# Ten scatters of token rows move behind the sends of their half bodies in a mixture-of-experts stage

### What does this kernel compute?

```python
x = x + s * g                       # end of layer 0
xn = _layernorm(x)
s = linear_attention(xn)            # layer 1, per block of 128 tokens in the kernel's tiling
router_logits = xn @ wg.T
topk_w, topk_idx = top_k(softmax(router_logits), 2)
h1 = einsum('th,eih->tei', xn, w1); h3 = einsum('th,eih->tei', xn, w3)
y = einsum('tei,ehi->teh', silu(h1) * h3, w2)
out = einsum('te,teh->th', expert_w, y)
x = x + s * silu(out)
```

### What was edited?

In the loop over the first five bodies the scatter of a half body is put behind the call of `send`. `len(later)` is 10 and `EARLY` is 5, so that each of the ten half bodies has one scatter, before and after. Nothing else is changed; both orders have the same instructions.

```diff
             for b in range(EARLY):
                 for i in range(2):
                     n = 2 * b + i
+                    send(b, i)
                     scatter_rows(pool, m, later[n * len(later) // (2 * EARLY):(n + 1) * len(later) // (2 * EARLY)], m.rows_scattered)
-                    send(b, i)
             with pool.Fori(EARLY, BODIES - 1) as b:
                 for i in range(2):
                     send(b, i)
```

### What does the profiler show before the change?

The page is one execution under the profiler, slowest core; times in us unless marked ns, Lnnn a source line. Parts: engine busy times, 40 slices in busy tenths (PEclk is TensorE's granted clock), DMA queues, the critical chain, the costliest instruction groups (busy, mean ns, idle before and its releaser), DMA issues. The chain is left out here.

```text
span 790.5 us, 15056 instructions
## 1 busy us (share of the span) xinstructions
PE 640.4 (81%) x4547; PEld 350.3 (44%) x4548; DVE 566.0 (72%) x1455; ACT 492.6 (62%) x860; POOL 334.5 (42%) x490
## 2 busy tenths in 40 slices
PE   4576667999999999999999868877444998999760
PEld 3455452333333333333333467765433555566430
DVE  3999996888888979797977757845434545556487
ACT  2287866999999999999999724334122434444452
POOL 0244443444444444444444330537271465555361
PEclk9799987999999999999999977969575999999895
DMA  7000000005555555555550050112011222222615
GB/s 190 15 27 27 15 29 25 1 2 101 100 100 100 100 100 100 100 100 100 100 100 4 1 186 1 55 55 73 21 51 33 61 68 70 71 73 67 186 58 159
DMA packets 76263, 55.83 MB, mean 71 GB/s; under 512 B 6528, under 2 KB 70848, under 8 KB 75968
## 3 DMA queue, kind: packets, MB, share of 16 engines
q1 hardware_dynamic: 70688, 45.84, 27.1%
q0 software_dynamic: 4352, 8.95, 3.4%
q10 hardware_dynamic: 1184, 0.56, 0.3%
HBM read 15.32 MB, written 28.48 MB: 55 GB/s over the span
## 5 line engine op out<-in xcount | busy, mean ns | idle before, releaser
L784 ACT ACTIVATE attend_prob<-attend_ring 128x1024 f32<-128x1024 f32 (+1 forms) x320 | 280.4, 954 | 16.8 <-PE attend_ring L930 14.9
L728 POOL TENSOR_SCALAR_AFFINE_SELECT attend_prob<-attend_prob 128x256 f32<-128x256 f32 x256 | 118.3, 485 | 142.2 <-ACT attend_prob L784 141.2
L950 PE MATMUL attend_ps_o<-attend_prob,attend_v_slot 128*32 128x512 f32 (+3 forms) x1536 | 157.4, 498 | 0.0
L1771 POOL DMA_INDIRECT expert_outputs<-expert_y_out,expert_goal_now x72 | 71.9, 998 | 70.0 <-DVE expert_y_out L1816 36.8
L930 PE MATMUL attend_ring<-attend_qk_slot 32*128 32x512 f16 (+3 forms) x672 | 80.1, 329 | 8.2 <-ACT attend_prob L784 6.3
L1024 POOL DMA_INDIRECT slots<-rows,slot_index x64 | 62.6, 978 | 46.7 <-DVE linear_norm_sum L1225 27.7
L1938 PE MATMUL expert_ps_h<-w,expert_x_t 128*128 x144 | 81.6, 649 | 0.8 <-ACT expert_x_t L1874 0.8
L1895 ACT ACTIVATE expert_tanh<-expert_ps_h 128x256 f32<-128x256 f32 x72 | 27.7, 385 | 74.9 <-PE expert_ps_h L1938 51.4
L930 PEld LDWEIGHTS attend_ring<-attend_qk_slot 32*128 32x128 f16 x672 | 22.4, 91 | 106.8 <-ACT attend_prob L784 37.6
L1800 DVE SCALAR_TENSOR_TENSOR expert_silu<-expert_tanh,expert_ps_h 128x256 f32<-128x256 f32 x72 | 30.3, 421 | 53.2 <-ACT expert_tanh L1895 33.5
L1960 PE MATMUL expert_ps_y<-w,expert_hidden_t 128*128 x288 | 48.9, 294 | 6.2 <-DVE expert_y_out L1816 3.7
(11 more groups left out here) (280 smaller groups left out, 1289.7 us busy)
## 6 DMA issues: line engine op xcount, KB each, us to landing
slots<-attend_zeros SPq DMA_DIRECT2D x24, 709.5 KB, 10.1
attend_qk_slot<-qk_parts SPq DMA_DIRECT2D x14, 512.0 KB, 3.1
x_pairs<-slots SPq DMA_DIRECT2D x72, 64.5 KB
expert_y_in<-expert_outputs SPq DMA_DIRECT2D x8, 512.0 KB, 6.2
xn_all<-project_xn SPq DMA_DIRECT2D x8, 256.0 KB, 2.3
w<-w_laid SPq DMA_DIRECT2D x1, 2048.0 KB, 7.7
rows<-rows SPq DMA_DIRECT2D x4, 512.0 KB
out<-expert_result SPq DMA_DIRECT2D x8, 256.0 KB, 3.1
```

The costliest lines, as they stand in the source:

```text
L728: ins = nc.gpsimd.affine_select(out=edge, in_=edge, compare_op=ALU.is_ge, fill=0.0, base=0, pattern=[[0, 2], [1, P]], channel_multiplier=-1)
L784: nc.scalar.activation(probs(k, pair)[:, :, 0:width], scores[:, :, 0:width], ACT.Exp, scale=HD ** -0.5).then_inc(exp_made[u][pair], 1)
L950: ins = nc.tensor.matmul(ps_o[RB * s:RB * (s + 1), off:QC], v4[slot][:, j, s], probs(k, s // 2)[:, s % 2, at:at + cols], start=j == 0, sto ...
L1771: pool.indirect_dma_start(m.outputs, bass.IndirectOffsetOnAxis(goal_now[i][:, j:j + 1], 0), y_out[i][:, j * P:(j + 1) * P], None).then_inc ...
```

### How fast was the old version?

| | |
|---|---|
| median of 3 runs | 791.23 us (790.57 to 791.6) |
| the profiled execution | 792.25 us, its span 790.5 us |
| TensorE busy | 640.4 us (81%) |
| VectorE busy | 566.0 us (72%) |
| ScalarE busy | 492.6 us (62%) |
| GpSimd busy | 334.5 us (42%) |
| indirect DMAs for `slots` (L1024) | 64, 978 ns each on GpSimd |
| indirect DMAs for `expert_outputs` (L1771) | 72, 998 ns each on GpSimd |
| the expert phase | from about 610 us to the end |

### What happened to the run time?

The edit cost 0.87% of the run time.

| | kernel before | changed kernel |
|---|---|---|
| median | 791.96 us (8 runs, 790.57 to 794.38) | 799.50 us (8 runs, 796.27 to 801.0) |
| ratio, 95% interval | | 1.0087 [1.007, 1.0103] |
| the profiled execution | 792.25 us, span 790.5 us | 799.91 us, span 798.2 us |
| TensorE busy | 640.4 us | 639.0 us |
| expert phase, from GpSimd's first instruction in it to the end of the span | 790.5 - 609.78 = 180.7 us | 798.2 - 612.23 = 186.0 us |

0.87% of 792 us is 6.9 us, 5.5 to 8.2 by the interval; the two medians lie 7.5 us apart. No engine has more work. Within the expert phase the profiles differ by 5.25 us; the phase also began 2.45 us later in this execution, of which more under the experiments.

What follows compares the result with a forecast made beforehand. The expert phase was taken as a pipeline paced by TensorE, which can't run ahead of the tiles SyncE loads. 791.2 us plus 6.0 for TensorE's wait before body 6 gave 797.2 us, range 794.6 to 799.4.

Steps and rivals of the forecast that it cites:

- the stand: TensorE without work ahead of body 6's first tile, from 684.9 us until its loads arrive: 5.8 to 6.7 us.
- the last of the ten scatters is waited for: End of body 5's sends: SyncE's loads of body 6's first tiles wait for this scatter, issued 7.0 us later.
- The strongest way not to be slower: Before body 6: scatter landed well before 678.4, loads have several us of room; 791.2 us, chance 0.07 within 0.2%.
- The other nine only take the places of their forerunners: GpSimd's queue: nine scatters after the first take their forerunners' places; nothing gained in the 6.54 us idle at the start.
- The slip is 7.0 us: GpSimd's last scatter goes from 675.71 us to behind the send ending at 682.74 us: 7.0 us later.
- The loads had 0.3 to 1.3 us to spare: Body 6's first three loads, issued by 681.63 us: 0.3 us spare before TensorE's turn, up to 1.3 if landing takes 2.
- Landing within 2.7 us: Last scatter before body 6: landed at most 2.7 us after its issue began; with the change landed by 685.4 us.
- The pushed sends of body 5 fall into the same stand: GpSimd, body 5: the moved scatter pushes the first send by 1.0 us, which falls into TensorE's wait, adding nothing.
- Everything later moves with body 6: Expert phase from body 6 on: everything later follows from that body and moves with it; sum plus 6.0 us.

### Why was the prediction right?

The prediction gave 797.2 us, plus 6.0; measured were 799.5 us against 791.96 us, and plus 6.9 by the ratio (1.0087 [1.007, 1.0103]). The mechanism held. That the sum came so near is in part luck: the stand was put too long, the slower clock behind it was not in the sum, and 1.65 us of the measured cost are not located.

- *Main cause of the slower time: the last of the ten scatters is waited for.* It held. SyncE may load body 6's first tiles only when all scatters have landed. The change put the last one 6.9 us later into the expert phase, SyncE's wait before it loads them lasted 9.9 us and ended with the landing of this scatter, and TensorE, which in the kernel before had turned (transposed) that first tile without a wait, stood without work for 5.15 us until the loads were there (5.35 us in a second profile). The chain of waits names each link: 2.30 us until the scatter had landed, SyncE's three loads, 1.70 us until the third was there. With this one scatter moved alone the kernel took 797.75 us, 1.0059 [1.0036, 1.0083] of the kernel before; with the other nine moved alone 794.63 us, 1.0022 [1.0008, 1.0036].
- *The strongest way not to be slower: the scatter had landed well before SyncE read the first place at 678.4 us, and SyncE was late for another cause.* It did not hold. SyncE's wait for the scatters ended at 678.0 us, 2.3 us after the issue of the last one began, and its two other conditions had been met by 676.83 us.
- *The other nine only take the places of their forerunners, at no cost.* It held, as far as can be told from zero: with all ten behind sends, but none behind the tenth half body's, so that the last kept its old place, the ratio was 1.0011 [0.9996, 1.0025]. The 0.22% with nine moved goes with a short stand of 1.97 us: two scatters in a row pushed the last by one issue, and SyncE took 0.8 us longer to issue the three loads.
- *The slip is 7.0 us.* It was 6.9 us.
- *The loads had 0.3 to 1.3 us to spare, so TensorE stands 5.8 to 6.7 us.* Mis-sized. The arrival of the loads was taken as 2.95 us, from a load near the end of the kernel, or as 2 us, for which no row was given; here it was 1.70 us. By it the loads, all issued by 681.63 us before, were there by about 683.3 us, 1.6 us ahead of the turn at 684.93. And the way from the scatter to the third load was 0.5 us shorter with the change (5.4 against 5.9 us). So the turn came 6.9 - 0.5 - 1.6 = 4.8 us later into the phase, as measured (80.0 against 75.2 us), and TensorE, ready 0.3 us sooner than before, stood 5.15 us.
- *Landing within 2.7 us.* It was a bound from SyncE's next step; measured were 2.30 us. The Trainium skill, "DMA: Bandwidth & Descriptors", section "Anatomy of one DMA — SWDGE (gpsimd) path", gives some 2.0 us plus bytes over 436 GB/s for a DMA from GpSimd, most of it the wait for the receipt of the write; for a scatter of 128 rows of 516 bytes that is an estimate of 2.15 us. The trace, with 2.30 us, lies 0.15 us above it; which part of a scatter takes this time no run here shows.
- *The pushed sends of body 5 fall into the same stand.* A copy of the scatter that no load waits for, put in the same place on top of nine moved, left the time as it was: 794.62 against 794.63 us. A cost of about 1 us would be lost in the spread of these runs.
- *Everything later moves with body 6.* Roughly. The first turn of body 6 came 4.8 us later into the phase, the second 6.3 us later: the 1.5 us between are the slower clock, granted at 0.80 and 0.78 of full speed in the two stretches of 4 us from 690 us on, a term that the prediction did not have. VectorE's reading of body 6's places came 6.4 us later (84.8 against 78.4 us). Of these 6.4 us, 0.6 came back within the next two half bodies, 5.8 stayed through the following bodies, and 0.5 came back ahead of the last body, which followed the one before it by 13.7 us instead of 14.2; the phase ended 5.25 us later. What gave the 1.2 us back was not looked into.

What stays open: 6.9 us (5.5 to 8.2) are measured by the ratio, and 5.25 us lie in the expert phase of the profiles. The start of that phase varied from 609.8 to 612.4 us over eight profiles, by 1.3 us between the two of the changed kernel alone. In the three kernels that kept the first scatter ahead of the first sends it began at 609.8 to 610.8 us, in the others at 610.3 to 612.4 us, which may be chance. Whether the remaining 1.65 us are such a spread or a cost of its own, ahead of the phase or in it, no run decides.

### What carries over to other kernels?

When instructions in a queue change places, look at what waits for the last of a counted set: nine of ten moves cost nothing that could be told from zero here, and the tenth set back the whole pipeline, since the consumer waits for the count. Read the spare time at that wait as a chain (issue, landing, the loads behind it, arrival), with each duration from the same stage, and the price of a slip is about the slip less the spare, and what the slower clock behind the stand adds (here 1.5 us right behind it). If something must come behind sends, let it be one that nobody waits for, or let the series end one place earlier.

### What did the runs show of the hardware that was not expected?

- The busy time of a scatter on GpSimd says nothing of its landing: 0.97 us of issue, and 2.30 us from the start of the issue to the release of SyncE. The Trainium skill, "Perfetto Trace Analysis", section "DMA Instruction — SWDGE (GPSIMD)", has the profiler's end of such an instruction at the end of descriptor generation, not of the transfer; the trace agrees.
- In the first five bodies VectorE at times waited ahead of its copy of a finished tile, the chain of waits calling it an unknown queue, for 1.60 us at 676.60 us in the changed kernel. By the order of the program this copy waits for the three earlier sends of its output buffer, and the last of them was issued at 670.72 us: 7.5 us, where a scatter of about the same size landed in 2.3 us. No run looked into it; waits with no named end are in the kernel before too (up to 1.69 us), and it is open how much of the length of these bodies they make. With a copy of the last scatter in its moved place such a wait was 2.36 us long, TensorE stood 2.07 us for it, and the granted clock was 0.63 of full speed in the 4 us from 682 us on. By the order of the program VectorE had no send to wait for there, and the cause is open.
- The clock of TensorE fell with a time of 5 us without work: two matmuls (line 1938) behind it took 1.91 us instead of 1.12 us, with 0.80 and 0.78 of full speed granted in the two stretches of 4 us around them, and 1.00 before. It fell with shorter ones too: with nine scatters moved TensorE stood 1.97 us, and 0.65 was granted in the 4 us from 686 us on; with the last scatter behind two of three sends it stood 3.70 us, and 0.62 was granted there. In the second profile of the changed kernel the 4 us from 690 us on had 0.50, which is 1.2 GHz throughout.
